# A new interleaving of two streams on five engines, with 84 filler matmuls in place of 50

### What does this kernel compute?

```python
def reference(x, ...):                     # x: 64 x 8192
    h = L0_tok(x)                          # conv1d+bn+relu+maxpool 8, conv1d+bn+relu+maxpool 4,
                                           # self-attention, strided conv1d+bn -> 64 x 128 x 64
    h = h + L0_attn(layernorm(h))          # linear attention in 8 heads, k and v normalised per head
    h = h + L0_ffn(layernorm(h))           # rmsnorm, rotary causal attention (4 heads), then a
                                           # mixture of 8 SiLU-gated experts, top 2
    h = h + L1_attn(layernorm(h))          # causal relu attention, divided by the row number
    h = h + L1_ffn(layernorm(h))           # mixture of 8 gelu experts, top 2
    return h
```

### What does the change do?

All digits of the two tables below are new, but for the order of the stores. No instruction of the real work is added or taken away. The fillers go from 28 to 41 in stream 0 and from 22 to 43 in stream 1, 50 to 84 in all. TensorE's string is 34 digits longer, one for each new filler; the other strings keep their lengths.

Of the 21 places, in order, the first 11 stand between the convolutions and the causal attention (36 fillers before, 51 after), the next 4 between that attention and the first routing (10, 18), the last 6 between the first mixture's output and the second routing (4, 15).

```diff
 KEEP_WARM = (
-    "013000503260240011000",
-    "600430300001030000101",
+    "032023332350132040302",
+    "321225322302244010113",
 )
 
 ORDER = {
     "sync": "1100",
-    "gpsimd": "220200120222110100120221211220112222222222202120101112000011111111000001000",
+    "gpsimd": "220012022202111000102122222112222220101222222102102111100101101100010110000",
     "tensor":
-        "0011000000111111101001111111111000000000001111110000000000100011000001010001001011100010010111110101"
-        "0111000010000001001001111011110001001100000111101101110011101111100011111000101111101110000101111000"
-        "0011111101000000011111101100001111000000",
+        "0011000000111011101010000110110111110010011000001111001111000000011010101010010010000001100101011100"
+        "0001011111110111011001001000000111111101101110101010001001110010010101011000111011100111101110110010"
+        "01111110101100011110000111101111010000000011011111000101000010101010100010",
     "scalar":
-        "0001011010100101110001000011000011011110110110100010011100101101011101011011100011110011111110000000"
+        "0010010110100111010010000000110011011110101101100101010100110011011011011101100011110101101110100000"
         "00",
     "vector":
-        "0011000011011000010000001011011110110101010101101100011000001111000011111212020110000110110210101000"
-        "0011010011011012111010110101120101011211011110011100000100011111100001011011111011110110101000000010"
-        "00100111111001000001011100110100000",
+        "0011001001011000010000001101011110111010010110101101100000010110010011112101011020000112211010110001"
+        "0100110001011021101110101210110001102001111111001011010100011111010000111110111110111101010000000100"
+        "00100110011101101000010110100001010",
 }
```

### What did one profiled run look like?

How to read it: one execution, slowest core, us unless ns; L and a number is a source line. 1 busy time by engine, 2 the same in 40 slices (tenths; PEclk the granted TensorE clock), 3 DMA queues, 4 the chain that set the end, 5 groups by cost and what they waited for, 6 DMA issues and landing times.

```text
span 180.0 us, 2401 instructions; the slowest of 8 cores (172.0 to 180.0 us)
## 1 busy us (share of the span) xinstructions
PE 156.3 (87%) x813; PEld 115.2 (64%) x819; DVE 134.1 (74%) x359; ACT 70.5 (39%) x153; POOL 59.0 (33%) x88
## 2 busy tenths in 40 slices
PE   7898988975894999999998699999999958698990
PEld 2333457443571374674975587889999937498980
DVE  6999744688669468755339969958599987896895
ACT  4059884521006115542336236554000232258910
POOL 8200000246768506000208993000003013550482
PEclk9999997597569669985869699989999996969998
DMA  6999500000000000000000000000000000000002
GB/s 137 184 397 338 163 0 5 0 0 0 0 0 0 5 0 0 0 0 0 4 0 0 2 0 0 0 0 4 0 4 0 0 0 2 0 4 0 0 0 58
DMA packets 2219, 5.89 MB, mean 33 GB/s; under 512 B 1248, under 2 KB 1376, under 8 KB 2080
## 3 DMA queue, kind: packets, MB, share of 16 engines
q1 hardware_dynamic: 2208, 5.75, 11.1%
HBM read 5.48 MB, written 0.26 MB: 32 GB/s over the span
## 4 chain that ended last, share of the span: by engine, by line
PE 62%; DVE 24%; ACT 6%; issue 5%; POOL 1%; DVEq 0%
PE PS L790 11%; PE PS L731 6%; PE PS L614 5%; DVE combined L1217 4%; PE PS L752 4%; PE PS L579 4%; PE PS L705 3%; DVE H L1224 3%; PE PS L812 3%; DVE hidden L1224 3%; PE PS L670 2%; PE PS L741 2%; PE PS L626 2%; DVE xw L1059 2%; PE PS L882 2%
## 5 line engine op out<-in xcount | busy, mean ns | idle before, releaser
L506 POOL TENSOR_TENSOR rstd<-var,neg_half 128x2 f32<-128x2 f32 (+1 forms) x10 | 7.8, 783 | 42.6 <-DVE var L1145 40.3
L790 PE MATMUL PS<-FT,w13h 128*128 128x512 f32 x44 | 19.0, 431 | 0.6 <-DVE hidden L1407 0.6
L790 PE MATMUL PS<-FT,w13l 128*128 128x512 f32 x44 | 18.3, 415 | 0.0
L1407 DVE TENSOR_TENSOR hidden<-PS,gates 128x512 f32<-128x512 f32 x22 | 14.5, 684 | 3.6 <-ACT gates L1019 3.5
L812 PEld LDWEIGHTS PS<-pack_moe,hidden 128*128 128x128 f32 x128 | 17.0, 192 | 0.0
L1019 ACT ACTIVATE gates<-PS 128x512 f32<-128x512 f32 x22 | 12.8, 598 | 10.6 <-PE PS L790 10.5
L812 PE MATMUL PS<-pack_moe,hidden 128*128 128x64 f32 x128 | 16.9, 265 | 0.0
L614 PE MATMUL PS<-zeros 128*128 128x512 bf16 x44 | 16.1, 471 | 0.9 <-issue 0.9
L809 PE MATMUL PS<-pack_moe,hidden 128*128 128x192 f32 (+1 forms) x48 | 12.1, 333 | 0.0
L1217 DVE TENSOR_TENSOR combined<-PS,WT 128x512 f32<-128x512 f32 x16 | 10.5, 678 | 1.9 <-PE PS L812 1.9
L1367 DVE TENSOR_REDUCE nmx<-PS 128x4 f32<-128x512 f32 x8 | 5.5, 690 | 8.1 <-PE PS L731 8.1
(11 more groups left out here) (233 smaller groups left out, 379.0 us busy)
## 6 DMA issues: line engine op xcount, KB each, us to landing
pack_moe<-moe SPq DMA_DIRECT2D x1, 1952.0 KB, 15.7
pack_att<-att SPq DMA_DIRECT2D x1, 1003.0 KB, 10.4
xw<-xtaps SPq DMA_DIRECT2D x4, 192.0 KB, 5.7
pack_const<-const SPq DMA_DIRECT2D x1, 518.0 KB, 7.5
pack_moe<-moe SPq DMA_DIRECT2D x1, 512.0 KB, 16.2
pack_tok<-tok SPq DMA_DIRECT2D x1, 386.0 KB, 6.7
out<-hidden SPq DMA_DIRECT2D x4, 64.0 KB, 1.7
pack_conv<-conv SPq DMA_DIRECT2D x1, 215.5 KB, 3.0
```

The source lines that it names most:

```text
L506: P.tensor_tensor(rstd[n][u][:, r], var[n][u][:, r], neg_half[:, r], ALU.pow).then_inc(rstd_ready[u], 1)
L790: ins = T.matmul(bank(u, k % 3), w[:, j, n, :].bitcast(F32R), FT[u][:, :, :].bitcast(F32R), start=(m == 0), stop=(m == 1))
L1407: V.tensor_tensor(hh[u][:, j, :], bank(u, (2 * j + 1) % 3), sa[j % 3][u][:, :], ALU.mult)\
```

### What were the times without the change?

| | |
|---|---|
| median of 3 runs | 179.99 us (178.86 to 183.83) |
| profiled execution, slowest core | 180.0 us span |
| profiled execution, all cores | 172.0 to 180.0 us |
| TensorE matmul busy | 156.3 us, 87% |
| VectorE busy | 134.1 us, 74% |
| ScalarE busy | 70.5 us, 39% |
| GpSimd busy | 59.0 us, 33% |
| chain that ended last | TensorE 62%, VectorE 24%, ScalarE 6%, issue 5% |

### What happened to the run time?

New time over old: 0.956, so faster.

| | before | after |
|---|---|---|
| median | 181.91 us (178.86 to 184.45, 4 runs) | 171.28 us (170.59 to 172.75, 4 runs) |
| profiled execution, slowest core | 180.0 us | 168.8 us |
| profiled execution, mean of 8 cores | 175.8 us | 165.4 us |
| profiled execution, mean clock of the 8 cores | 0.907 | 0.980 |
| TensorE busy | 156.3 us (87%) | 150.0 us (89%) |

The change made the kernel faster: the ratio is 0.956, with a 95% interval of 0.945 to 0.967.

The account below looks back on a forecast made before the run. TensorE was taken to bound the kernel (62% of the chain of waits), at a cost set by its clock: 172.0 - 1.7 = 170.3 us, plus 3.6 us of filler time, order zero, gives 174 us, range 167 to 181 us.

Parts of the forecast that it names:

- The clock loss between 25 and 60 us: Slowest core, short dependent steps of two streams: clock 0.77 and 0.73 while TensorE waits between them; added fillers mostly go there.
- The size of the clock: TensorE on all cores: about 1.2 us per 0.01 of clock; lifted to about 0.95, the slowest core comes to 170.3 us.
- The fillers' own time: 34 new fillers on TensorE at 0.21 us each, half of them on the chain, add 3.6 us.
- The order, put at zero: New order of chunks leaves all work as it was, may add or save a few waits: zero, some 4 us uncertainty.
- The rival: Fillers too late to lift the clock, 0.38 us each before real work, half on chain: 186 us; slower by over 2%: 0.13.

### Why the prediction came out right, and which step of it failed

The main cause of the 10.6 us (181.9 to 171.3) is TensorE's clock, which both parts of the change raise, from 0.905 to 0.974 in the mean of all cores and executions. The mean core, that is the mean of the eight cores' spans, gained 10.1 us; between cores of equal clock (0.940 to 0.950) only 1.9 us are left, 171.0 to 169.1. The two parts crossed, with medians of all runs, mean core and mean clock over all executions, and the mean span of those cores whose clock lay in one range (their number in brackets; for the kernel before from all its executions):

| order | fillers | median us | mean core us | mean clock | cores at 0.940 to 0.950 | cores at 0.962 to 0.970 |
|---|---|---|---|---|---|---|
| before | 50 | 183.9 (181.9 beside after) | 176.2 | 0.905 | 171.0 (5) | none |
| before | 84 | 177.9 | 171.7 | 0.958 | 174.2 (4) | 170.2 (9) |
| after | 50 | 176.2 | 169.8 | 0.940 | 169.3 (7) | 166.7 (12) |
| after | 84 | 171.3 | 166.1 | 0.974 | 169.1 (3) | 166.9 (7) |
| after | none | 187.9 | 182.0 | 0.805 | none | none |

The forecast took the quickest core's 172.0 us less 1.7 for a clock of 0.95 on every core, added 3.6 us for the new fillers' own time, and put the order at zero: 174 us.

- **The clock loss between 25 and 60 us, and that fillers remove it: right.** The slowest core had 0.77 and 0.73 in these stretches and has 1.00 in both after. With the order of before kept, the fillers alone left 0.96 and 0.84 there on the slowest core, raised the mean clock from 0.905 to 0.958 and took 4.5 us off the mean core (6.0 off the median; the ratio of 0.980 has an interval of 0.965 to 0.994). The Trainium skill, "TensorE: Matmul & The Clock Gate", Part 1 (The HAM clock gate), says that the throttled state is the default and that activity releases it; the runs agree in the mean, with 0.805 without fillers and 0.974 with 84, though single stretches that are recorded busy throughout stood at 0.50 (last section).
- **The size of the clock, 1.2 us for each 0.01 and 0.95 on all cores: about right for the whole change, not for the fillers alone.** After, the slowest core of each of four executions had 0.934 to 0.960, and in the profiled one a core pays 1.5 us for each 0.01. With the order of before and 84 fillers the slowest core had 0.924 to 0.932; in the profiled execution its stretch at the end of the attention, from 75 to 90 us, stayed at 0.50.
- **The fillers' own time, 3.6 us: near the truth in the old order, too dear in the new.** In the order of before, 0.053 of clock at 1.2 us for each 0.01 would be 6.4 us, and the mean core gained 4.5, so an estimate of their price is 1.9 us; between cores of equal clock it is 3.2 us (171.0 to 174.2). In the new order cores of equal clock differ by 0.2 us either way (169.3 and 169.1, 166.7 and 166.9). The forecast let half of the new fillers lie on the chain; in fact the chain after holds less filler than before, 6.2 us against 8.8.
- **The order, put at zero with some 4 us of uncertainty: the step that failed.** It is worth 7.7 us of the median at 50 fillers and 6.6 at 84. The reason given, that no amount of work changes, is true and beside the point. The order decides when TensorE has to wait, and the clock moved with it: at 50 fillers the order alone lifted the mean clock by 0.035, at 1.2 us for each 0.01 some 4.2 of the mean core's 6.4 us. At equal clock and 84 fillers it still saves 3.3 us (170.2 to 166.9). Two cores at 0.991 differ by 3.2, of which 1.8 lie in the first mixture's up-projections; there TensorE had stood idle for 1.7 us before the second stream's turn, as VectorE split that stream behind a routing step of the first. That this one step of VectorE's order causes the 1.8 us is read from the two traces; no run moves it alone.
- **Why 174 was near 171.3 all the same: partly luck.** The fillers alone, which is all that the sum describes, gave 177.9 us and not 174. The slowest core's clock stayed below 0.95, and the sum adds spans of cores while the time of every execution is 1.8 to 2.1 us longer than its slowest core's span, for which it has no term. The order, put at zero, then gave 6.6 us back. The errors had opposite signs.
- **The rival, fillers that come too late and cost 6.5 us more, 186 us: not seen.** With all engines in one order, old or new, 84 fillers were quicker than 50. Of its mechanism, fillers in front of real work, the old order shows the price above, 1.9 to 3.2 us.

How the order's gain is shared between the halves of the kernel is shown by cores of equal clock, and not by the medians. With before's order up to the first routing the kernel took 173.5 us, with before's order from there on 174.0; these overlap. Of the 3.3 us at equal clock, the old early half costs 0.5 and the old late half 2.5. The mean clock falls the other way, to 0.964 with the old early half and to 0.973 with the old late half, against 0.974. No run moves fillers from place to place with their number kept, so which of the 21 places count is open.

### What carries over to other kernels?

Where several streams share in-order engines and the clock falls with idle time, count a new order as a change of the clock too, and read it at equal clock (cores of one clock) to see what it saves besides. What filler matmuls cost depends on the order that they stand in: 34 more of them cost some 2 to 3 us at equal clock in the old order and next to nothing in the new, and they gave back more than that in both. Do not expect to move one engine's order alone: here, with TensorE's or VectorE's alone put back, the kernel was slower than with the whole old set.

### What did the runs show of the hardware that was not expected?

- A half clock can last while TensorE is recorded busy without a gap. With TensorE's old order in the new schedule, the slowest core had 15.00 of 15 us busy between 75 and 90 us at a granted clock of 0.50. After, core 4 has 14.47 of 15 us busy at 0.60 where core 0 has 14.42 at 1.00. Recorded busy time does not tell whether the clock is full; what sets off the fall on some cores and not on others, with the same program, no run here shows.
- Not all of the clock that was missing before is a fall to half. Cores 6 and 7 of the kernel before stood at 0.81 for some 5 us in the middle of the up-projections, which cost the slowest core about 1 us by estimate (5.0 us at 0.19 below full). Why, no run here shows; core 6:

```profile
115.00:120.00 5.00, 5.00 (x21) 4.17 (x20) 3.66 (x6) 2.74 (x6) 0.00 (x0) 0.81 0.00 0
```

- One engine in the wrong order costs the clock too: 187.0 us with VectorE's old order and 193.0 with TensorE's, against 177.9 with all old orders and as many fillers, at mean clocks of 0.936 and 0.902 against 0.958. The waits are the larger part with VectorE's: at a clock of 0.962 to 0.970 its cores took 175.8 us (3 cores), against 170.2 with all old orders.
